# Three norms and the maxima of an attention moved in a two-block transformer kernel: order, waits, warming matmuls and PSUM banks

## The chip, the cores and the metric

The kernel runs on the 8 cores of one Trainium2 chip, each with its own program data and none talking to another. The metric is the device time of the slowest core in microseconds, as the median of several runs.

## The reference

The input x is (2, 1024, 256) in float32. Two blocks follow each other.

```
# block 0 (T = 1024, D = 256), t = cond
mod   = t @ Wm + bm                       # six vectors: shift, scale, gate, twice
a_y   = s5(ln(y) * (1 + scale_a) + shift_a)      # diagonal complex scan over T, 64 states, plus D_diag * u
y     = y + gate_a * a_y
cond  = t @ Wc + bc                       # scale_c, shift_c
y_mod = (ln(y) * (1 + scale_c) + shift_c) * (1 + scale_ff) + shift_ff
y     = y + gate_ff * (gelu(y_mod @ W1 + b1) @ W2 + b2)      # hidden width 1024
# block 1 (16 heads of 16)
x_mod = rms(x) * (1 + scale_msa) + shift_msa
q, k, v = split(x_mod @ qkv_w);  q, k = rope(rms(q, lnq_w)), rope(rms(k, lnk_w))
x = x + gate_msa * (softmax(q k^T / 4) v @ proj_w + proj_b)
h = rms(x) * (1 + scale_mlp) + shift_mlp
x = x + gate_mlp * (silu(h @ w1_w) * (h @ w3_w) @ w2_w)      # width 704
```

The output has the shape of x.

## The kernel before, in words

A core takes one of the 2 sequences and a quarter (256) of its 1024 tokens as its own. It computes block 0 and the keys and values for all 1024 tokens, in four chunks of 256, and the queries, the attention output and the last feed-forward for its own 256. Chunk 1 in the kernel's numbering is always the core's own. Each engine has a program written out by hand, and they meet at counting semaphores; there is no scheduler. The order of the calls in a block (`@block.tensor`, `@block.vector`, `@block.scalar`, `@block.gpsimd`, `@block.sync`) is the order of the work.

**Norms.** DVE takes the sums (`norm_stats`, L756), POOL raises to the power -1/2 (`rstd`, L557), DVE applies (`norm_apply`, L776), TensorE transposes into T_BANK (`norm_T`, matmuls at L1513), ACT writes the columns out with scale and shift (L1283). There are such norms for s5 (four chunks), ff (four), k (four) and the last mlp. A norm's rstd stands in POOL's own order.

**Front.** The modulation vectors are products with one column (`vectors`, matmuls at L1529). The s5 stage runs per chunk: s5_in (L1544), a scan on DVE (L845 to L853), a one-column product that carries the state (L1551), s5_direct (L1558) and s5_out (L1567). Warming matmuls on zeros (`keep_warm`, L1523) stand at places given by WARM_S5 and the like. DVE's `take_mods(6, 14, ...)` and the four operations behind it make the scale and shift of the ff norms (semaphore scal_set, second count). POOL's `low_of` (L593, operations at L598) splits the weights: w1_lo = w1 - w1_hi, then w2_lo.

**Feed-forward.** A float32 product is made of three in a shorter format, with high and low parts of both sides. `hidden_first` (L1571) makes the hidden units of chunk 0 in one product, in four pairs of column groups, `hidden(c, lo, hi)` (L1583) those of chunks 1 to 3; ACT applies gelu (L1358) and makes the high part (L1366), DVE the low part (`part_h`, L991). `ff_out(c, j)` (L1599, matmuls at L1607) makes the output from 8 slices for each of two token tiles, 48 matmuls a chunk. `ff_residual` (L812, operations L815 and L820) adds it. `unit(u)` (L1611) makes key and value rows of a chunk, or the query rows (u = 2), with matmuls at L1624. Each unit then goes through sums, root, `qk_scale` (L1072), a rotation shared by POOL (`rotate`, L676 and L678) and DVE, and a split into bf16 parts (`qk_split`, `mid_part`, `low_part`).

**Attention.** Four groups of four heads, eight blocks of 128 keys each: 32 blocks. TensorE makes scores (L1789), ACT the exponential (L1487), TensorE the product with the values (`p_v`, L1801), two blocks later, into an accumulator: bank 4 for groups 0 and 2, bank 5 for groups 1 and 3, of each only the first 256 columns. Beside that goes a stream made by `plan_stream` (L407): 64 maxima of scores (TensorE L1748 into a bank, DVE L1165 out of it), for each group a shift (DVE `shift_split`, L1176 to L1182, TensorE `shift_T`, L1757 with its transpose at L1759, DVE `shift_copy`, L1186), and for each group an output (`out_T`, L1772 with transposes at L1775, DVE `attn_out`). Entries of the stream use banks in turn, and each waits until the entry that last used its bank was read (bank_used). In the 32 blocks those are banks 6 and 7. The first 24 maxima stand ahead of block 0; RATE = 2 gives each of blocks 0 to 19 two. A block's first entry stands between its scores and p_v, the others behind p_v.

## Time and profile before

| what | value |
|---|---|
| median of 3 runs | 233.75 us (233.59 to 234.09) |
| the profiled execution | 233.88 us |
| its span, slowest core (core 0) | 232.1 us |
| spans of the 8 cores | 227.6 to 232.1 us |
| TensorE matmul busy | 207.8 us, 90% of the span |
| DVE busy | 164.1 us, 71% |
| ACT busy | 112.1 us, 48% |
| POOL busy | 71.2 us, 31% |

The span runs from the first to the last instruction of a core; the execution's time is longer by what lies around it (1.78 us here). Busy times of engines overlap. TensorE's busy time says where it had a matmul in flight, not how fast that ran: the granted clock is a row of its own. Times in the rows are microseconds from the span's start.

### The profile page before, as it was taken

The numbers are of one execution on the slowest core, as the hardware profiler recorded it, in microseconds if no ns is written. First come the engines' busy times: TensorE is split into PE (matmuls) and PEld (weight loads), VectorE is DVE, ScalarE is ACT, GpSimd is POOL, SyncE is SP. The second block draws the span as 40 slices with busy tenths as digits, with TensorE's granted clock in tenths as the row PEclk, the third lists the DMA queues.
The fourth block names the chain that finished last, engine by engine and source line by source line (L and its number), as shares of the span: only waits on it lengthen the run. The fifth ranks groups of instructions, "written<-read, shape, count | busy, mean of one in ns | idle before, by whom it ended". The sixth has DMA issues, their size and how long they took to land.

```text
span 232.1 us, 3796 instructions; the slowest of 8 cores (227.6 to 232.1 us)
## 1 busy us (share of the span) xinstructions
PE 207.8 (90%) x1401; PEld 146.3 (63%) x1401; DVE 164.1 (71%) x385; ACT 112.1 (48%) x184; POOL 71.2 (31%) x104
## 2 busy tenths in 40 slices
PE   8799799599689999999699778797898999999995
PEld 3487699489589869879668323433343444534994
DVE  4958979948742667878896879899888887504312
ACT  6161952225611762862584631515565667853210
POOL 3152011907989535414754163105000000001000
PEclk9959999889979999999799999999999999999999
DMA  5999970000000000027009047091000000000001
GB/s 96 268 280 336 315 268 30 3 0 1 1 1 3 0 0 3 0 45 138 0 0 181 1 89 96 2 311 62 0 3 0 1 3 1 3 1 0 3 0 45
DMA packets 19314, 15.04 MB, mean 65 GB/s; under 512 B 13216, under 2 KB 16736, under 8 KB 19296
## 3 DMA queue, kind: packets, MB, share of 16 engines
q1 hardware_dynamic: 19296, 14.80, 24.3%
q8 instruction: 11, 0.18, 0.3%
q14 instruction: 7, 0.06, 0.1%
HBM read 11.38 MB, written 0.26 MB: 50 GB/s over the span
## 4 chain that ended last, share of the span: by engine, by line
PE 32%; issue 27%; DVE 16%; POOL 14%; DMA 6%; ACT 2%; SPq 1%; POOLq 0%; DVEq 0%; ACTq 0%
PE P L1624 7%; PE P L1607 5%; PE P L1595 4%; DMA s_buf<-in_L_cond_w_w 4%; DMA work<-in_L_cond_Wm 3%; PE P L1902 2%; POOL w_lo L598 2%; PE P L1513 2%; POOL nrm L565 2%; POOL s_buf L678 2%; PE P L1544 2%; POOL s_buf L613 1%; PE P L1580 1%; PE P L1529 1%; PE P L1892 1%
## 5 line engine op out<-in xcount | busy, mean ns | idle before, releaser
L1165 DVE TENSOR_REDUCE pmax<-P 128x1 f32<-128x512 f32 x64 | 41.7, 687 | 7.0 <-PE P L1748 6.9
L1487 ACT ACTIVATE s_buf<-P 128x1024 f32<-128x1024 f32 x32 | 32.6, 1023 | 16.6 <-PE P L1789 16.1
L1523 PE MATMUL P<-zeros_bf 128*128 128x512 bf16 x96 | 26.0, 402 | 2.0 <-DVE s_buf L1078 1.0
L1748 PE MATMUL P<-work,q_st 96*128 96x512 bf16 x64 | 23.4, 384 | 4.0 <-DVE pmax L1165 2.3
L565 POOL TENSOR_TENSOR nrm<-nrm,minus_half 128x2 f32<-128x2 f32 x13 | 10.3, 794 | 54.4 <-DVE nrm L767 53.8
L1358 ACT ACTIVATE s_buf<-P,small 128x256 f32<-128x256 f32 x32 | 13.4, 468 | 18.5 <-PE P L1580 9.8
L1801 PE MATMUL P<-s_buf,v_all 128*32 128x256 f32 x256 | 20.2, 391 | 0.1
L1607 PE MATMUL P<-w_hi,h_hi 128*128 128x256 f32 x64 | 19.5, 305 | 0.0
L1789 PE MATMUL P<-q_st,work 98*128 98x256 bf16 x128 | 19.4, 273 | 0.1
L1607 PE MATMUL P<-w_lo,h_hi 128*128 128x256 f32 x64 | 18.5, 289 | 0.0
L1607 PE MATMUL P<-w_hi,h_lo 128*128 128x256 f32 x64 | 18.5, 289 | 0.0
L1523 PEld LDWEIGHTS P<-zeros_bf 128*128 128x128 bf16 x96 | 9.5, 103 | 12.8 <-issue 2.3
L1366 ACT ACTIVATE h_hi<-s_buf 128x512 fp32r<-128x512 f32 x16 | 9.8, 628 | 15.8 <-PE P L1607 15.6
L1748 PEld LDWEIGHTS P<-work,q_st 96*128 96x128 bf16 x64 | 6.0, 96 | 17.5 <-DVE pmax L1165 12.4
L1624 PE MATMUL P<-w_qkv,u_k 128*128 128x512 f32 (+1 forms) x40 | 16.8, 562 | 0.3 <-ACT u_k L1283 0.3
L1789 PEld LDWEIGHTS P<-q_st,work 98*128 98x128 bf16 x128 | 11.6, 97 | 7.7 <-issue 2.9
L991 DVE TENSOR_TENSOR h_lo<-s_buf,h_hi 128x512 fp32r<-128x512 f32 x16 | 12.8, 815 | 1.9 <-ACT h_hi L1366 1.9
L563 POOL TENSOR_TENSOR nrm<-mv,epsilons 128x2 f32<-128x2 f32 x8 | 2.8, 347 | 35.7 <-DVE mv L774 35.7
L1607 PEld LDWEIGHTS P<-w_hi,h_hi 128*128 128x128 f32 x64 | 12.8, 200 | 0.5 <-issue 0.5
L1607 PEld LDWEIGHTS P<-w_lo,h_hi 128*128 128x128 f32 x64 | 12.7, 199 | 0.5 <-issue 0.5
L1595 PE MATMUL P<-u_hi,w_hi 128*128 128x256 f32 x48 | 10.9, 310 | 2.3 <-issue 2.2
L1283 ACT ACTIVATE u_k<-P,scal 128x256 f32<-128x256 f32 x12 | 6.1, 560 | 13.8 <-DVE scal L1014 7.2
(228 smaller groups left out, 460.2 us busy)
## 6 DMA issues: line engine op xcount, KB each, us to landing
v_all<-in_L_cond_W SPq DMA_DIRECT2D x2, 1024.0 KB, 17.3
work<-in_L_cond_adaln_w SPq DMA_DIRECT2D x1, 1536.0 KB, 23.8
s_buf<-in_L_cond_w_w SPq DMA_DIRECT2D x2, 704.0 KB, 7.0
work<-in_L_cond_Wm SPq DMA_DIRECT2D x1, 768.0 KB, 14.4
w_qkv<-in_L_cond_qkv_w SPq DMA_DIRECT2D x1, 768.0 KB, 12.0
s_buf<-in_L_cond_w_w SPq DMA_DIRECT2D x1, 640.0 KB, 8.5
x_tok<-in_x SPq DMA_DIRECT2D x2, 256.0 KB, 5.6
work<-in_L_cond_Wm SPq DMA_DIRECT2D x1, 512.0 KB, 6.3
```

Source lines behind the costliest of these rows:

```text
L565: g.tensor_tensor(out=nrm[:, z, 2, :], in0=nrm[:, z, 1, :], in1=minus_half[:, 0:OT], op=ALU.pow).then_inc(rstd_ready, 1)
L991: v.tensor_tensor(out=h_lo[:, m, :], in0=h_full[:, p % 2, :].rearrange("p (a n) -> p a n", a=2), in1=h_hi[:, m, :].bitcast(F32), op=SU).th ...
L1165: v.tensor_reduce(out=pmax[:, m, hd, t, half:half + 1], in_=bank, axis=AX.X, op=ALU.max).then_inc(bank_used, 1)
L1358: ins = a.activation(h_full[:, p % 2, z * CH:(z + 1) * CH], P23[:, p % 2 * BANK + z * CH:p % 2 * BANK + (z + 1) * CH], ACT.Gelu_apprx_tanh ...
L1487: a.activation(probs[:, b % (PV_LAG + 1), :], (P01, P23)[b % 2][:, :], ACT.Exp).then_inc(p_ready, 1)
L1523: mm(bank, zeros_bf[:, :], zeros_bf[:, :].unsqueeze(1).to_broadcast([P, BANK // P, P]), start=True, stop=True)
L1595: ins = mm(P23[:, at:at + CH], w[:, k, m * P:(m + 1) * P], u[c % 2][:, k, :], start=(i == 0 and k == 0), stop=(i == 2 and k == KD - 1))
L1607: ins = mm(FF_OUT[:, j * D:(j + 1) * D], h[:, k, tk], w[:, k, :], start=(k == 0 and i == 0), stop=(k == FC - 1 and i == 2))
L1624: ins = mm(unit_tile(u, j), lhs, w_qkv[:, k, cols], start=(k == 0), stop=(k == KD - 1))
L1748: return mm(bank, q_st[0:SP_ROWS, h, t * P:(t + 1) * P], k_st[0:SP_ROWS, h, half * BANK:(half + 1) * BANK], start=True, stop=True)
L1789: ins = mm((P01, P23)[b % 2][:, hd * OWN:(hd + 1) * OWN], k_st[0:ST_ROWS, h, t * P:(t + 1) * P], q_st[0:ST_ROWS, h, :], start=True, stop=True)
L1801: ins = mm(P45[32 * hd:32 * (hd + 1), (n % 2) * BANK:(n % 2) * BANK + OWN], v_all[:, t, QD * n + hd, :], probs[:, b % (PV_LAG + 1), hd * O ...
```

## The change

It has these parts. (1) SP issues the rest of w_mod and w_cond ahead of row_gate and w_ff1. (2) TensorE: the first four modulation vectors are made two and two, with 2 and 3 warming matmuls behind them (6 before); the 6 warming matmuls behind s5_in(1) go; the later vectors are spread over the s5 stage; 7 warming matmuls (WARM_FIRST) come in front of the transposes of norm ff 0; the transposes of norm ff 1 go in front of the gate rows; hidden(3) runs through all four pairs in front of norm k 2's transposes, and ff_out(3, 0) is cut in two around unit(3). (3) POOL: the split of w1 waits for scal_set 2, not z_ready 4; rstd of k 0 goes into the loop of the rotation tables; the memsets of the tails and of v_all go behind rstd ff 3 and add_bias(2). (4) DVE: ff_residual(3) goes in front of qk_scale(3). (5) ACT: ff_columns(1) goes in front of two gate copies and a spare copy; k_columns(2) goes behind gelu(3, 3). (6) Attention: blocks 0 to 5 get 1, 1, 2, 3, 3, 2 maxima; the shift of groups 1 and 2 comes one maximum behind the group's last, not two; shifts, and outputs 0 to 2, go to columns 256 and up of bank 4 or 5, the one whose accumulator is idle; the second projection goes from block 28 to 29.

```diff
+BLOCK_MAXIMA = (1, 1, 2, 3, 3, 2)
-SHIFT_LAG = (1, 2, 2)
+SHIFT_LAG = (1, 1, 1)
-WARM_S5 = (18, 6, 6)
+WARM_S5 = (18, 2, 3)
+WARM_FIRST = 7
-PROJ_AT = (24, 28)
+PROJ_AT = (24, 29)
...
-                    add(int(RATE * (b + 1)) - int(RATE * b))
+                    add(BLOCK_MAXIMA[b] if b < len(BLOCK_MAXIMA) else RATE)
...
+                    if kind in ("shift", "out") and arg < NQ - (kind == "out"):
+                        bank = 4 + arg % 2
+                    else:
+                        bank = 2 + turn % 2 if i == 0 else (6, 7, 4, 5)[turn % 4] if i == 1 else 6 + turn % 2 if kind == "max" or pos < last_max else 6
+                        turn += 1
...
+        def place_of(bank, kind):
+            return bank_of(bank)[:, OWN:] if kind in ("shift", "out") and bank in (4, 5) else bank_of(bank)
...
             d(x_tok[:, 2 * OT:, :], x_rows[:, 2 * OT:, :]).then_inc(ld_x, 16)
+            d(w_mod[:, :, 3 * D:], rows("L0_cond_Wm")[:, :, 3 * D:]).then_inc(ld_mods, 16)
+            d(w_cond, rows("L0_cond_Wc")).then_inc(ld_mods, 16)
             d(row_gate.rearrange("p a d -> p (a d)"), A["gate_bias"].partition_broadcast(P)).then_inc(ld_rows, 16)
             d(w_ff1, rows("L0_cond_W1")).then_inc(ld_w1, 16)
-            d(w_mod[:, :, 3 * D:], rows("L0_cond_Wm")[:, :, 3 * D:]).then_inc(ld_mods, 16)
-            d(w_cond, rows("L0_cond_Wc")).then_inc(ld_mods, 16)
...
             pool.wait_ge(w1_high, 1)
-            pool.wait_ge(z_ready, NCH)
+            pool.wait_ge(scal_set, 2)
             applied("ff", 0)
             low_of(w1_lo, w_ff1, w1_hi, w1_parted)
...
             for weights, lo, hi in ((lnq_w, NT, RT), (small[:, SMALL["lnk"]], 0, NT)):
+                if lo == 0:
+                    rstd("k", 0)
...
-            rstd("k", 0)
             rstd("ff", 3)
+            pool.wait_ge(s5_out_ready, NCH)
+            for z in range(2):
+                g.memset(slot_view(z)[:, :, SLOTS:, :], 1.0).then_inc(tails_set, 1)
             applied("ff", 3)
             add_bias(2)
+            pool.wait_ge(w1_parted, 1)
+            pool.wait_ge(w2_parted, 1)
+            pool.wait_ge(h_ready, HP)
+            g.memset(v_all[:, :, :, DH:2 * DH], 0.0).then_inc(v_ones_set, 1)
+            pool.wait_ge(v_ones_set, 1)
+            g.memset(v_all[:, :, :, DH:DH + 1], 1.0).then_inc(v_ones_set, 1)
             rotate(0)
...
             qk_sums(3)
+            ff_residual(3)
             qk_scale(3)
-            ff_residual(3)
...
             gelus(0, 2, HP)
-            spare_in(3)
+            ff_columns(1)
             act.wait_ge(gates_mm, 2)
             gate_in(2, P67[:, 0:D])
             gate_in(3, P67[:, D:2 * D])
-            ff_columns(1)
+            spare_in(3)
...
             gelu(3, 2)
-            k_columns(2)
             high(3, 2)
             gelu(3, 3)
+            k_columns(2)
...
-            vectors([(w_mod, condT, m) for m in range(4)], FF_OUT, 0).then_inc(mods_mm, 1)
+            vectors([(w_mod, condT, m) for m in range(2)], FF_OUT, 0)
             keep_warm(WARM_S5[1], S5_WARM)
+            vectors([(w_mod, condT, m) for m in range(2, 4)], FF_OUT, 2).then_inc(mods_mm, 1)
+            keep_warm(WARM_S5[2], S5_WARM)
...
             s5_in(1)
-            keep_warm(WARM_S5[2], S5_WARM)
             carry(1)
             norm_T("s5", 2)
+            s5_direct(1)
             pe.wait_ge(mods_used, 2)
-            s5_direct(1)
+            pe.wait_ge(ld_mods, 16 * 2)
+            vectors([(w_mod, condT, m) for m in range(6, 8)], P67[:, BANK:], 0)
             s5_in(2)
             carry(2)
+            vectors([(w_mod, condT, m) for m in range(8, 9)], P67[:, BANK:], 2)
             pe.wait_ge(cg_ready, 1)
             s5_out(0)
-            pe.wait_ge(ld_mods, 16 * 2)
-            vectors([(w_mod, condT, m) for m in range(6, 10)], P67[:, BANK:], 0)
+            vectors([(w_mod, condT, m) for m in range(9, 10)], P67[:, BANK:], 3)
+            vectors([(w_cond, condT, m) for m in range(1)], P67[:, BANK:], 4)
             norm_T("s5", 3)
             s5_out(1)
+            vectors([(w_cond, condT, m) for m in range(1, 2)], P67[:, BANK:], 5)
             s5_in(3)
-            vectors([(w_cond, condT, m) for m in range(2)], P67[:, BANK:], 4)
+            vectors([(w_cond, condT, m) for m in range(2, 4)], P67[:, BANK:], 6).then_inc(mods_mm, 1)
             s5_direct(2)
             carry(3)
-            vectors([(w_cond, condT, m) for m in range(2, 4)], P67[:, BANK:], 6).then_inc(mods_mm, 1)
             s5_out(2)
+            keep_warm(WARM_FIRST, P67[:, 0:BANK])
             norm_T("ff", 0)
...
             hidden_first(3, HP)
+            norm_T("ff", 1)
             pe.wait_ge(gates_copied, 1)
             gate_rows(P67[:, 0:D], w_ada, silu_b, 2)
             gate_rows(P67[:, D:2 * D], w_ada, silu_b, 5).then_inc(gates_mm, 1)
-            norm_T("ff", 1)
...
-            hidden(3, 1, 3)
+            hidden(3, 1, HP)
             norm_T("k", 2)
-            hidden(3, 3, HP)
+            ff_out(3, 0, range(HP))
             unit(3)
-            ff_out(3, 0)
+            ff_out(3, 0, range(HP, FC))
             ff_out(3, 1)
...
             def shift_T(bank, m):
                 pe.wait_ge(mstep, SHIFT_STEPS * (m + 1))
+                reach(pe, pv_copied, m - 1)
...
                 if t == 0:
                     reach(pe, pv_copied, n - 1)
-                    pe.wait_ge(bank_used, STREAM_FIRST)
+                    pe.wait_ge(bank_used, STREAM_AT["shift", n] + 1 if n > 0 else STREAM_FIRST)
...
-                        pe.wait_ge(pv_copied, NQ - 1 if b == PROJ_AT[1] else NQ - 2)
+                        if b == PROJ_AT[1]:
+                            pe.wait_ge(bank_used, STREAM_AT["out", NQ - 2] + 1)
```

## Rows read from the trace of the kernel before

**Rows 1.** The page's 40 slices of 5.8 us: granted TensorE clock in tenths.
```profile
PEclk9959999889979999999799999999999999999999
```

**Rows 2.** The list of the cores: span and mean granted TensorE clock.
```profile
core 0: 232.1 us, clock 0.963
...
core 3: 227.6 us, clock 0.985
```

**Rows 3.** Windows, core 0: length, busy time by engine, granted clock, DMA.
```profile
128.00:130.00 2.00, 1.04 (x10) 0.74 (x11) 1.18 (x5) 1.15 (x2) 0.69 (x1) 1.00 0.00 0
```

**Rows 4.** Timeline, core 0, TensorE, first and second hidden product: start, length, what, idle before.
```profile
44.69 3.44 PE L1580 MATMUL P<-u_k,v_all 128*128 128x256 f32 x8 [2.49 <-ACT u_k L1283]
...
50.77 1.89 PE L1580 MATMUL P<-u_k,v_all 128*128 128x256 f32 x8
```

**Rows 5.** Timeline, core 3, TensorE, the same two products.
```profile
41.96 1.97 PE L1580 MATMUL P<-u_k,v_all 128*128 128x256 f32 x8 [2.48 <-ACT u_k L1283]
...
46.36 1.89 PE L1580 MATMUL P<-u_k,v_all 128*128 128x256 f32 x8
```

**Rows 6.** Timeline, core 1, TensorE, the first of them.
```profile
42.02 3.25 PE L1580 MATMUL P<-u_k,v_all 128*128 128x256 f32 x8 [2.49 <-ACT u_k L1283]
```

**Rows 7.** Timeline, core 0, DVE and POOL, 40 to 44 us.
```profile
40.98 5.39 POOL L598 TENSOR_TENSOR w_lo<-v_all,w_hi 128x512 fp32r<-128x512 f32 x4 [2.33 <-DVE xn L787]
...
41.12 1.15 DVE L745 SCALAR_TENSOR_TENSOR scal<-mods 128x2 f32<-128x2 f32 x1
...
42.19 0.15 DVE L741 TENSOR_TENSOR scal<-mods 128x2 f32<-128x2 f32 x1
42.37 1.12 DVE L1014 TENSOR_TENSOR scal<-scal,mods 128x2 f32<-128x2 f32 x1
```

**Rows 8.** Timeline, core 0, TensorE: six warming matmuls, sixteen of the vectors.
```profile
22.01 1.46 PE L1523 MATMUL P<-zeros_bf 128*128 128x512 bf16 x6
...
30.43 1.84 PE L1529 MATMUL P<-small,work 128*128 128x1 f32 x16
```

**Rows 9.** Timeline, core 0, ACT and TensorE, 61 to 64 us.
```profile
61.13 0.71 ACT L1294 ACTIVATE spare<-x_tok,small 128x512 f32<-128x512 f32 x1
...
61.74 0.64 ACT L1335 ACTIVATE gate<-P 128x256 f32<-128x256 f32 x2
...
64.05 0.48 PE L1595 MATMUL P<-u_hi,w_hi 128*128 128x256 f32 x2 [2.20 <-issue]
```

**Rows 10.** Timeline, core 0, POOL, DVE and TensorE, 75 to 79 us.
```profile
75.65 1.81 POOL L664 MEMSET v_all<- 128x2048 f32 x1
...
76.02 0.68 DVE L991 TENSOR_TENSOR h_lo<-s_buf,h_hi 128x512 fp32r<-128x512 f32 x1
...
78.97 0.63 PE L1513 MATMUL P<-ident,xn 128*128 128x128 f32 x4 [0.52 <-DVE xn L785]
```

**Rows 11.** Timeline, core 0, TensorE at norm k 2, POOL at norm k 3.
```profile
112.95 0.78 PE L1513 MATMUL P<-ident,xn 128*128 128x128 f32 x4 [1.93 <-DVE xn L785]
...
128.16 0.69 POOL L565 TENSOR_TENSOR nrm<-nrm,minus_half 128x2 f32<-128x2 f32 x1 [2.19 <-DVE nrm L767]
```

**Rows 12.** Timeline, core 0, DVE and TensorE, in the attention.
```profile
156.09 5.51 DVE L1165 TENSOR_REDUCE pmax<-P 128x1 f32<-128x512 f32 x9 [0.43 <-PE P L1748]
...
165.51 0.22 PE L1759 MATMUL P<-ident_bf,shifts 128*16 128x128 bf16 x1 [0.65 <-DVE pmax L1165]
...
167.22 0.60 PE L1789 MATMUL P<-q_st,work 98*128 98x256 bf16 x4
...
178.87 0.22 PE L1759 MATMUL P<-ident_bf,shifts 128*16 128x128 bf16 x1 [0.65 <-DVE pmax L1165]
...
179.46 0.44 PE L1775 MATMUL P<-ident,pv_sb 128*128 128x128 f32 x2 [0.38 <-DVE pmax L1165]
...
191.51 0.44 PE L1775 MATMUL P<-ident,pv_sb 128*128 128x128 f32 x2 [0.35 <-DVE pmax L1165]
```

**Rows 13.** Window, core 0, 18 to 44 us: columns as in rows 3.
```profile
18.00:44.00 26.00, 22.63 (x143) 19.65 (x142) 23.81 (x62) 11.51 (x20) 5.88 (x10) 1.00 0.62 204
```

More of the change, by code:

```diff
@@ L437, in plan_stream @@
             blocks.append([("out", NQ - 1)])
-            planned, last, pos = [], {}, 0
+            planned, last, pos, turn = [], {}, 0, 0
             last_max = max(i for i, e in enumerate(e for entries in blocks for e in entries) if e[0] == "max")
@@ L442, in plan_stream @@
                 for kind, arg in entries:
-                    bank = 2 + pos % 2 if i == 0 else (6, 7, 4, 5)[pos % 4] if i == 1 else 6 + pos % 2 if kind == "max" or pos < last_max else 6
+                    if kind in ("shift", "out") and arg < NQ - (kind == "out"):
[3 more added lines that the diff above has]
+                        turn += 1
                     planned[-1].append((pos, kind, arg, bank, last.get(bank, -1)))
@@ L655, in _ @@
             pool.wait_ge(rope_w, 1)
-            pool.wait_ge(s5_out_ready, NCH)
-            for z in range(2):
-                g.memset(slot_view(z)[:, :, SLOTS:, :], 1.0).then_inc(tails_set, 1)
-            pool.wait_ge(w1_parted, 1)
-            pool.wait_ge(w2_parted, 1)
-            pool.wait_ge(h_ready, HP)
-            g.memset(v_all[:, :, :, DH:2 * DH], 0.0).then_inc(v_ones_set, 1)
-            pool.wait_ge(v_ones_set, 1)
-            g.memset(v_all[:, :, :, DH:DH + 1], 1.0).then_inc(v_ones_set, 1)
             def rotate(u):
@@ L1213, in stream @@
                     dve.wait_ge(bank_ready, pos + 1)
-                    {"max": take_max, "shift": shift_copy, "out": attn_out, "part": part_copy}[kind](bank_of(bank), pos, i)
+                    {"max": take_max, "shift": shift_copy, "out": attn_out, "part": part_copy}[kind](place_of(bank, kind), pos, i)
             early = STREAM[0]
@@ L1597, in hidden, with ff_out @@
                     ins.then_inc(h_ready, 1)
-            def ff_out(c, j):
+            def ff_out(c, j, ks=range(FC)):
                 if j == 0:
@@ L1602, in ff_out @@
                 tk = slice(j * P, (j + 1) * P)
-                for k in range(FC):
+                for k in ks:
                     if j == 0 and k % 2 == 0:
@@ L1607, in ff_out @@
                         ins = mm(FF_OUT[:, j * D:(j + 1) * D], h[:, k, tk], w[:, k, :], start=(k == 0 and i == 0), stop=(k == FC - 1 and i == 2))
-                if j == OT - 1:
+                if j == OT - 1 and FC - 1 in ks:
                     ins.then_inc(ff_out_ready, 1)
@@ L1780, in stream @@
                     reach(pe, bank_used, before + 1)
-                    {"max": max_scores, "shift": shift_T, "out": out_T, "part": part_T}[kind](bank_of(bank), arg).then_inc(bank_ready, 1)
+                    {"max": max_scores, "shift": shift_T, "out": out_T, "part": part_T}[kind](place_of(bank, kind), arg).then_inc(bank_ready, 1)
             def scores(n, t):
```

## The prediction

> **What bounds the kernel now.** I read four views, in this order. The page's 40 slices show TensorE busy nearly throughout, and a granted clock below full in a few slices, down to 5 tenths in the third (11.6 to 17.4 us) [rows 1]: the engine that sets the pace also loses time to its own clock, which is either at 2.4 GHz or at half of it, 1.2. The list of the cores says who is last: core 0 at 232.1 us with a mean clock of 0.963, core 3 at 227.6 with 0.985 [rows 2]. The shorter span goes with the higher clock, so a clock fall is the unit in which this kernel's cores differ. A window shows what does not bring it down: from 128 to 130 us the clock stays at 1.00, although TensorE was busy for only 1.04 of 2 us [rows 3]. A wait of about 1 us is not enough, then, and in core 0 the falls after the first 20 us come behind waits of about 2 us or more: 2.49 us before 44.69 [rows 4], 2.20 us before 64.05, 1.93 us before 112.95 (both below). The timeline then says what those three waits are for, and these are the places that the change edits.
>
> A fall has a price that can be read by comparing cores. In core 0 the first hidden product of chunk 0 starts at 44.69 and the second at 50.77: 6.08 us [rows 4]. In core 3, which has no fall there, the same pair starts at 41.96 and 46.36: 4.40 us [rows 5]. One fall costs 1.68 us of matmul time. Core 1 starts the first product at 42.02 [rows 6], 2.67 us ahead of core 0: that is the price of the early fall in the third slice, which core 0 has and core 1 has not.
>
> **The change, part by part.**
>
> *Front.* DVE computes the feed-forward scale and shift just when POOL splits the w1 weights (from 40.98 us, four operations, 5.39 us), and two operations on 2 columns take 1.15 and 1.12 us [rows 7]. The one between them on the same 2 columns took 0.15 [rows 7]. POOL now waits for that scale and shift (scal_set) instead of z_ready, so each of the two loses about 1 us; the set is ready at about 41.6 instead of 43.5. What ends last is then TensorE's transposes of chunk 0, behind which ACT writes the columns. Ahead of them the modulation vectors are spread: 12 of the 32 one-column matmuls that stood behind the first s5_out move ahead of it, where TensorE waited for DVE and ACT. At 1.84 us for 16 that is 1.4 us less [rows 8]; I take 0.15 us off, as s5_out(0) itself starts that much later, and get 1.25. The seven WARM_FIRST matmuls cost 7 x 0.22 = 1.5 us (1.46 us for 6, at their start-to-start spacing) [rows 8]. So the transposes come 0.3 to 0.4 us later than now and end at 41.7; the first hidden product starts at 42.9, not 44.69: **1.75 us**. Its wait is gone, with warming matmuls in its place, and with it the fall: **1.7 us**. The six warming matmuls that go from behind s5_in(1) cost nothing here, since TensorE then waits for DVE anyway. Nor does SP's new order: the rest of w_mod and w_cond, which the spread vectors now want early, go ahead of row_gate and w_ff1. What hides it is that all four are read microseconds after they land; if that cover is gone, ACT's copy of w1 (w1_hi) is late, and s5_columns(3) behind it.
>
> The early fall is not repaired by my reading. Around it there are now 5 warming matmuls instead of 6, in two groups. I leave it in: bounds are 2.67 us of gain (it goes) and some loss (rivals).
>
> *Norm of chunk 1.* Its transposes and ACT's columns go ahead of the gate rows. ACT ran the spare copy (0.71 us) and two gate copies (0.64) first [rows 9], and TensorE waited 2.20 us until 64.05 [rows 9]. ACT now starts the columns at the end of the last high copy: **1.05 us** earlier (62.27 to about 61.2). The wait left is about 1.2 us, near the 1 us wait that brought no fall [rows 3], so the fall of 65.5 us goes too: **1.7 us**, the price taken from rows 4 and 5. The copies that are put back (gate, spare) are next read by POOL and DVE behind other work. Bounds: 0 and 1.7.
>
> *Key norm of chunk 0.* POOL's rstd waits behind the tables and three memsets. The norm's transposes start at 78.97 after waiting 0.52 us [rows 10]. With rstd inside the tables' loop the wait goes: **0.5 us**. Behind it on POOL stand the key half of the tables (read by rotate(0), some 15 us later), rstd ff 3 and the tails, for which SP's transposes wait; SP still has low_done ahead of it then, so nothing is lost. The v_all memset (1.81 us [rows 10]) now stands behind add_bias(2), beside DVE's square roots of unit 0. In the row of now a two-input operation of DVE started inside it and took 0.68 us, its usual time [rows 10], so I cost the new place at nothing. The Trainium skill's page "SBUF — State Buffer", section "Who interferes with whom", says that DVE's copy and tensor_scalar can hold or wait for the port pair that GpSimd uses, for the whole length of the other's instruction. By that rule a tensor_scalar there could wait up to the memset's length, and the sum would be about 0.5 us worse.
>
> *Chunk 3 and key norm 2.* TensorE waited 1.93 us until 112.95 and then had the fall [rows 11]. The hidden product of pair 3 now fills that wait and the first half of ff_out(3) stands between the norm and unit 3. TensorE alone would gain 1.4 us of wait and 1.7 us of clock. But the next thing is late: DVE's split of unit 2 and POOL's low part behind it are not moved, ACT's key columns now stand behind gelu(3, 3), and rstd of key norm 3, at 128.16 now [rows 11], gets rotate(3) in front of it, whose input qk_scale(3) now stands behind the residual. Bounds: 0 and 3.1 us. I take **0.85**, from what stands in rstd's way: the residual 1.6 us earlier, less what is left of the rotation.
>
> *Attention.* DVE is saturated at its start: nine maxima in 5.51 us without a gap [rows 12]. TensorE is held at the banks, and scores(6) starts at 167.22. With one maximum in blocks 0 and 1, scores(2) no longer queues behind four of them; the maxima owed come in blocks 3 and 4 at 3 each, where DVE's 0.2 us of slack per block is used up. Followed block by block I get scores(6) at 166.4: **0.8 us**. In this stretch the transposed shift waited 0.65 us [rows 12] for a bank read by a maximum; that is part of the 0.8. In block 12 the shift starts at 178.87 after a bank wait of 0.65, and the output transposes at 179.46 after one of 0.38 [rows 12]. In the idle accumulator's bank the shift starts when DVE's split is done, at about 178.3, and the output follows its maximum at once. That is 0.57 + 0.38, less 0.1 for the maximum that now stands between them: **0.85**. The output transposes at 191.51 waited 0.35 [rows 12]: **0.35**. The two new waits (pv_copied in shift_T, bank_used in p_v) are for events over 1 us old; behind the second stand p_v and then the next block's scores. PROJ_AT moves one projection by a block: nothing.
>
> **Sum.** 1.75 + 1.7 + 1.05 + 1.7 + 0.5 + 0.85 + 0.8 + 0.85 + 0.35 = 9.55 us. Profiled span 232.1 - 9.55 = 222.55; its execution took 233.88, 1.78 beyond its span, hence 224.3. The median shown, 233.75, is 0.13 lower: 224.2. About 0.2% is what a measurement here can tell from no change.
>
> **Rivals.**
>
> *The early fall goes as well.* For it: vectors and warming matmuls alternate, so the stretch with only one-column matmuls is halved. Against: fewer warming matmuls. 224.2 - 2.67 = 221.5. Chance 0.13.
>
> *Falls stay or move.* The removed six warming matmuls leave TensorE waiting about 2 us for DVE near 19 to 24 us in cores without the early fall, and the 1.2 us wait behind the gate rows may still bring one. One or two falls of 1.7 us: 225.9 to 227.6. For it: every wait of 1.9 us or more in core 0 past 20 us had a fall. Against: the last core has the early fall, and there its wait is shorter. Chance 0.24.
>
> *DVE gives back what attention gains.* Maxima 3 and 3 could hold TensorE longer than the first two blocks freed, and the k stage may stay bound by DVE: 2.0 and 0.85 us fall away: 227.0. Chance 0.09.
>
> *Slower.* Without the six warming matmuls the clock, once down at 11 us, finds no dense stretch until the first hidden product. Eight matmuls took 3.44 us in core 0 where most of them met the half clock, 1.97 in core 3 [rows 4, 5], so 1.75 times as long. TensorE is busy 22.6 of 26 us from 18 to 44 us [rows 13], 1.5 of it warming [rows 8]: 21.1 x 0.75 = 16 us more, less 3.4 us of idle: 224.2 + 12.6 = 236.8. It decides where more than 9.5 us is lost this way. Against: s5_in, s5_direct and s5_out stay, and the clock came back before the six. Chance 0.03.
>
> *It does not do what it says*: the scale and shift are no later than now because of POOL, and all waits find other owners: 233.7. Chance 0.03.
>
> **Numbers.** My forecast has 0.48, with its own range 222.8 to 225.4. The range of 8 in 10 reaches down to the early fall's going with 0.5 us beside it, and up to two staying falls with the 0.85 us of the k stage lost beside them: 221.0 to 228.5. Faster 0.94, same 0.02, slower 0.04 (the slower rival, and a third of the last; the rest of the last is the 0.02).
>
> **What would show it.** Right: the two 2-column operations at about 0.2 us; no fall between 40 and 70 us; u_hi(1) ready about 1 us after the gate rows; no 0.65 us bank wait before a shift. Wrong: 0.50 windows that remain at these places, or maxima whose backlog holds scores(5) and scores(6) at the old distance from scores(0).

## The result, and the profile after

Median of 6 runs 227.65 us (225.64 to 237.49), beside 233.35 us (231.85 to 234.09) for six runs of the kernel before: ratio 0.9743, 95% interval 0.9689 to 0.9797. That is faster, and inside the range of 221.0 to 228.5, but 3.4 us above the 224.2 that was forecast. The profiled execution took 228.41 us at a span of 226.6. (The ratio leaves out the disturbed run of 237.49 us; the median of the other five is 227.18, 3.0 us above the forecast.)

Below, a "fall" is a stretch in which TensorE's granted clock is at half, the "early fall" the one near 11 us. The list of the cores of the kernel after shows where the distance to the forecast is:

```profile
core 2: 223.0 us, clock 0.983
...
core 4: 222.0 us, clock 1.000
...
core 7: 226.6 us, clock 0.977
```

Core 4 ran at full clock from end to end, which no core of the kernel before did. Core 7 alone sets the time, 4.6 us behind it. The timeline of core 7's TensorE (start, length, what, idle before) begins where the six warming matmuls stood:

```profile
21.44 0.67 PE L1523 MATMUL P<-ident,xn 128*128 128x128 f32 x4 [2.39 <-DVE xn L797]
...
22.84 1.71 PE L1539 MATMUL P<-small,work 128*128 128x1 f32 x8
24.41 3.76 PE L1554 MATMUL P<-u_s,s_buf 128*128 128x256 f32 x8
...
29.10 3.76 PE L1577 MATMUL P<-s_buf 128*128 128x256 f32 x8
```

and its windows (length, busy time of PE, PEld, DVE, ACT, POOL, granted clock, DMA share, GB/s):

```profile
22.83:26.20 3.37, 3.37 (x14) 3.07 (x13) 3.20 (x6) 3.31 (x8) 0.00 (x0) 0.50 1.01 321
26.20:29.70 3.50, 3.50 (x13) 3.00 (x12) 1.50 (x6) 1.43 (x1) 0.89 (x2) 0.50 1.06 395
29.70:33.07 3.37, 3.37 (x11) 2.74 (x9) 0.17 (x1) 0.00 (x0) 0.00 (x0) 0.50 0.69 126
33.07:36.00 2.93, 2.93 (x21) 2.71 (x21) 2.79 (x5) 1.60 (x4) 0.00 (x0) 1.00 0.75 208
```

Behind a wait of 2.39 us the clock is at half (1.2 GHz) for 10.2 us. Cores 0, 1, 3, 4 and 6 have the same wait (2.38 to 2.40 us) and no fall, so the wait does not decide it. The first hidden product starts at 45.16 in core 7, at 40.71 in core 0 and at 41.61 in core 2, which had the early fall:

```profile
45.16 1.10 PE L1590 MATMUL P<-u_k,v_all 128*128 128x256 f32 x4 [0.37 <-ACT u_k L1293]
```
```profile
40.71 1.53 PE L1590 MATMUL P<-u_k,v_all 128*128 128x256 f32 x6 [0.37 <-ACT u_k L1293]
```
```profile
41.61 1.75 PE L1590 MATMUL P<-u_k,v_all 128*128 128x256 f32 x7 [0.37 <-ACT u_k L1293]
```

So the new fall is worth 4.45 us. The early one costs 0.9 instead of 2.67 [rows 4, 6]: in core 2 the same wait is 1.16 us instead of 2.38, so it takes up 1.2. The falls near 43, 65 and 113 us are gone from all eight cores. What answers to [rows 7], core 0's DVE:

```profile
39.07 0.16 DVE L755 SCALAR_TENSOR_TENSOR scal<-mods 128x2 f32<-128x2 f32 x1
39.15 0.15 DVE L751 TENSOR_TENSOR scal<-mods 128x2 f32<-128x2 f32 x1
39.33 0.16 DVE L1024 TENSOR_TENSOR scal<-scal,mods 128x2 f32<-128x2 f32 x1
```

Two operations that took 1.15 and 1.12 us take 0.16 each. A new delay shows in core 4, POOL and DVE at the new place of the v_all memset, and the transposes of key norm 1 on TensorE:

```profile
76.56 1.80 POOL L699 MEMSET v_all<- 128x2048 f32 x1
```
```profile
77.05 1.35 DVE L1057 TENSOR_SCALAR qvar<-qsum 128x32 f32<-128x32 f32 x1
```
```profile
86.92 0.63 PE L1523 MATMUL P<-ident,xn 128*128 128x128 f32 x4 [0.82 <-DVE xn L795]
```

The tensor_scalar, 0.18 us in the kernel before, ends at 78.40, just behind the memset (78.36). The attention of core 4, TensorE:

```profile
155.91 0.22 PE L1775 MATMUL P<-ident_bf,shifts 128*16 128x128 bf16 x1 [0.82 <-DVE shifts L1192]
...
168.92 0.22 PE L1775 MATMUL P<-ident_bf,shifts 128*16 128x128 bf16 x1 [0.42 <-issue]
...
169.58 0.44 PE L1791 MATMUL P<-ident,pv_sb 128*128 128x128 f32 x2
```

The first shift waits 0.82 us for DVE's split where it waited 0.65 for a bank [rows 12]; only the owner of the wait has changed.

By stages (core 3 or 1 before, core 4 after): first hidden product to hidden(1, 0) 17.7 to 16.5 us; hidden(1, 0) to unit(0) 16.8 to 14.8; unit(0) to the transposes of key norm 2 **32.1 to 32.9**; those to key norm 3's 17.1 to 16.2; first scores to the last norm's transposes 56.9 to 55.8. The second and the fourth of these hold a fall before and none after. Only one core of the kernel before, core 7, had no fall in the fourth, behind the same wait:

```profile
110.08 0.63 PE L1513 MATMUL P<-ident,xn 128*128 128x128 f32 x4 [1.93 <-DVE xn L785]
...
126.36 0.63 PE L1513 MATMUL P<-ident,xn 128*128 128x128 f32 x4 [0.47 <-DVE xn L785]
```

That is 16.3 us from key norm 2 to 3, as good as the 16.2 of the kernel after: the wait of 1.93 us cost nothing there, only the fall did.

### The profile page after: what moved, and what is told of

Read it like the earlier page. It is cut to its first block, busy times and chain, and to the rows that moved or that the text cites. A ratio compares the mean times of both kernels' runs of the same rounds, so it can differ in the third digit from the quotient of the medians.

```text
span 226.6 us, 3797 instructions; the slowest of 8 cores (221.6 to 226.6 us)
## 1 busy us (share of the span) xinstructions
PE 205.8 (91%) x1401; PEld 143.8 (63%) x1401; DVE 165.2 (73%) x385; ACT 111.9 (49%) x184; POOL 74.0 (33%) x104
## 4 chain that ended last, share of the span: by engine, by line
PE 34%; issue 26%; DVE 20%; POOL 7%; DMA 6%; ACT 4%; SPq 1%; POOLq 0%; ACTq 0%; DVEq 0%
PE P L1577 4%; PE P L1539 3%; PE P L1590 3%; PE P L1605 3%; PE P L1634 3%; DMA s_buf<-in_L_cond_w_w 3%; POOL s_buf L680 3%; PE P L1617 3%; PE P L1554 2%; PE P L1919 2%; DMA work<-s_buf 2%; DVE prm L747 2%; PE P L1523 2%; POOL s_buf L623 2%; DVE s_buf L1112 1%
## 5 line engine op out<-in xcount | busy, mean ns | idle before, releaser
L1497 ACT ACTIVATE s_buf<-P 128x1024 f32<-128x1024 f32 x32 | 32.6, 1024 | 15.6 <-PE P L1805 15.4
L1533 PE MATMUL P<-zeros_bf 128*128 128x512 bf16 x96 | 26.7, 409 | 2.0 <-DVE s_buf L1088 1.0
L1368 ACT ACTIVATE s_buf<-P,small 128x256 f32<-128x256 f32 x32 | 13.4, 470 | 14.5 <-PE P L1590 8.1
L1805 PE MATMUL P<-q_st,work 98*128 98x256 bf16 x128 | 19.4, 273 | 0.4 <-ACT s_buf L1497 0.2
L1634 PE MATMUL P<-w_qkv,u_k 128*128 128x512 f32 (+1 forms) x40 | 16.5, 555 | 0.9 <-ACT u_k L1293 0.9
L1376 ACT ACTIVATE h_hi<-s_buf 128x512 fp32r<-128x512 f32 x16 | 9.9, 629 | 14.8 <-PE P L1617 14.6
L1763 PEld LDWEIGHTS P<-work,q_st 96*128 96x128 bf16 x64 | 6.0, 96 | 16.2 <-DVE pmax L1175 11.4
L608 POOL TENSOR_TENSOR w_lo<-v_all,w_hi 128x512 fp32r<-128x512 f32 x8 | 11.7, 1492 | 3.9 <-DVE scal L1024 3.0
L1523 PE MATMUL P<-ident,xn 128*128 128x128 f32 x52 | 8.1, 278 | 5.1 <-DVE xn L795 2.6
L1617 PEld LDWEIGHTS P<-w_hi,h_hi 128*128 128x128 f32 x64 | 12.3, 192 | 0.5 <-issue 0.5
L573 POOL TENSOR_TENSOR nrm<-mv,epsilons 128x2 f32<-128x2 f32 x8 | 2.3, 285 | 30.8 <-DVE mv L784 30.8
```

The source lines that it names most:

```text
L608: ins = g.tensor_tensor(out=lo[:, k, n], in0=w[:, k, n], in1=hi[:, k, n].bitcast(F32), op=SU)
L1368: ins = a.activation(h_full[:, p % 2, z * CH:(z + 1) * CH], P23[:, p % 2 * BANK + z * CH:p % 2 * BANK + (z + 1) * CH], ACT.Gelu_apprx_tanh ...
L1497: a.activation(probs[:, b % (PV_LAG + 1), :], (P01, P23)[b % 2][:, :], ACT.Exp).then_inc(p_ready, 1)
L1523: ins = nc.tensor.transpose(T_BANK[:, k * CH + j * P:k * CH + (j + 1) * P], src[:, j, k * P:(k + 1) * P], ident[:, :])
L1533: mm(bank, zeros_bf[:, :], zeros_bf[:, :].unsqueeze(1).to_broadcast([P, BANK // P, P]), start=True, stop=True)
L1617: ins = mm(FF_OUT[:, j * D:(j + 1) * D], h[:, k, tk], w[:, k, :], start=(k == 0 and i == 0), stop=(k == FC - 1 and i == 2))
```

## The experiments

Beside the ratio to the kernel before, each run lists span and mean clock of every core, and two numbers from the timed runs are used below: the median span of cores at a clock of 0.999 or more ("full-clock cores": 221.7 us in the kernel after, 15 of 40) and the mean over runs of the slowest core's span (225.5 us there). The first shows what order is worth, the second adds what the falls take. Between kernels measured on different chips a difference of some tenths in the first may be the chip's.

**The six warming matmuls put back** into the kernel after.

```diff
             s5_in(1)
+            keep_warm(6, S5_WARM)
             carry(1)
```

> The kernel after, with the six warming matmuls put back behind s5_in(1). Theory (the long wait of 2.4 us for DVE's normalized tokens of chunk 2, which the six left behind, brings the fall at 22.8 us of the slowest core): in every core TensorE's wait there is about 1 us again, no core has a fall between 19 and 34 us, the slowest core is one with an early fall or none, its span 222.0 to 223.2 instead of 226.6, the time 223.8 to 224.9. The matmuls lie in a wait and cost nothing in the cores without a fall. Rival 1 (that fall comes from the vectors and warming matmuls re-spread ahead of 12 us, or from the chip, whatever is put there): the fall near 22.8 us appears again in some core, time about 227.5. Rival 2 (the six stand on the path): cores at full clock go from 222.0 to 223.3.

226.23 us, where 223.8 to 224.9 was expected; ratio 0.9687 (0.9649 to 0.9724). This interval overlaps that of the kernel after, so the time alone does not show what the six are worth. Core 0, TensorE:

```profile
18.59 1.46 PE L1533 MATMUL P<-zeros_bf 128*128 128x512 bf16 x6
...
21.25 0.67 PE L1523 MATMUL P<-ident,xn 128*128 128x128 f32 x4 [1.09 <-DVE xn L797]
```

The wait is 1.09 us and no core has a fall between 19 and 34 us. Full-clock cores stay at 221.7: the six cost them nothing. But the slowest core, core 6, had 224.8, not 222.0 to 223.2. It had the early fall, from 11.15 to 17.98 us, and with the wait filled nothing takes that up any more: its first hidden product is 2.0 us late. Another 1.0 us was lost before the first scores, behind a fall of 6.8 us:

```profile
120.38:127.21 6.83, 6.37 (x24) 3.64 (x23) 5.46 (x11) 4.27 (x6) 1.47 (x3) 0.50 0.01 4
```

Core 7 had the early fall too:

```profile
42.16 1.97 PE L1590 MATMUL P<-u_k,v_all 128*128 128x256 f32 x8 [0.37 <-ACT u_k L1293]
```

That is 2.1 us behind the 40.1 of core 0. Rival 2 holds for such cores alone (core 2 of the kernel after is at 41.61). The mean of the slowest core went from 225.5 to 224.3 us. Five of the eight cores had a fall near 120 us, in a stretch of waits of 0.5 to 1.2 us; those of 3.4 us cost 0 to 0.5 us up to the first scores.

**The six alone taken out** of the kernel before.

```diff
-            keep_warm(WARM_S5[2], S5_WARM)
             carry(1)
```

> The kernel before, with only the six warming matmuls behind s5_in(1) taken out. Theory (a wait over 2 us brings the fall there): in cores without the early fall a fall near 22 us appears, of up to 10 us length, and a first hidden product 1 to 4.5 us later than 42.0; cores with the early fall stay as they are, since their wait is about 1.3 us. The slowest core gets up to 2 us longer: 233.5 to 236. Rival 1 (the six are idle cover and nothing more): no new fall, 233.4 as before. Rival 2 (the slower case of the prediction: half clock through the whole S5 stage): above 240.

Ratio 0.9999 (0.9962 to 1.0035). Four of eight cores had a fall near 22 us, none of the other four, one of which had an early fall. Windows of core 0:

```profile
19.00:22.04 3.04, 1.13 (x9) 0.96 (x8) 2.83 (x18) 0.92 (x3) 0.92 (x3) 1.00 1.02 302
22.04:25.46 3.42, 3.42 (x14) 3.08 (x13) 3.20 (x6) 3.37 (x8) 0.00 (x0) 0.50 1.03 344
25.46:30.00 4.54, 4.54 (x31) 4.19 (x31) 3.37 (x9) 2.29 (x3) 0.89 (x2) 1.00 0.97 288
```

The fall is there, as the theory says, but 3.4 us long, and the first hidden product comes at 42.6 to 43.0 instead of 42.0. The wait alone makes a cheap fall; the 10 us need something else of the change.

All profiles together say the same of the cause. Eleven of them are of kernels with the six in place: none of their 88 cores had a fall between 19 and 34 us. Three are of kernels without (the kernel after, this one and the next): 10 of their 24 cores had one.

**Vectors back** at their old places, in the kernel after.

```diff
-            vectors([(w_mod, condT, m) for m in range(6, 8)], P67[:, BANK:], 0)
             s5_in(2)
             carry(2)
-            vectors([(w_mod, condT, m) for m in range(8, 9)], P67[:, BANK:], 2)
             pe.wait_ge(cg_ready, 1)
             s5_out(0)
-            vectors([(w_mod, condT, m) for m in range(9, 10)], P67[:, BANK:], 3)
+            vectors([(w_mod, condT, m) for m in range(6, 10)], P67[:, BANK:], 0)
...
```

> The kernel after (six warming matmuls still out), with the modulation vectors from s5_in(2) on at their old places instead of spread. Theory (the wait of 2.4 us at 19 to 21.5 us brings a fall, and the one-column vectors that follow it make it last; the spreading gives nothing to the first hidden product, which waits for DVE): the wait stays, falls near 22 us still appear in some cores, 3.4 us long instead of 10.2, first hidden product in those cores at most 1 us late, and cores at full clock as with the kernel after (first hidden product 40.1 to 40.7, spans 221.7); mean of the slowest core's span 0.5 to 1.5 us less than the 225.5 of the kernel after. Forecast of the prediction (spreading worth 1.25 us): full-clock cores up to 1.25 us longer. Rival (length and place of the fall have nothing to do with the vectors): a fall of 10 us again in some core, time as the kernel after.

Ratio 0.9735 (0.9706 to 0.9764). Five of eight cores had a fall near 22 us, each of 3.4 us; core 3:

```profile
21.35:24.77 3.42, 3.38 (x14) 3.30 (x15) 3.21 (x7) 3.37 (x10) 0.00 (x0) 0.50 1.06 308
24.77:30.00 5.23, 5.23 (x35) 4.82 (x34) 4.04 (x10) 2.84 (x3) 0.89 (x2) 1.00 1.01 294
```

One of 48 core spans had a mean clock of 0.977 or less; in the kernel after 8 of 40 had. That fits the theory that the spread one-column products let the fall last; one long fall was seen in a trace, so its length there is not shown beyond that. The mean of the slowest core's span is 225.4 us, as in the kernel after, not 0.5 to 1.5 less. The other half of the theory fell: full-clock cores are at 223.0, not 221.7. Spreading is worth 1.3 us, as the prediction's 1.25 had it, **when** the seven WARM_FIRST matmuls stand in front of the norm; the slowest core lies 2.4 us above the full-clock cores here and 3.8 us in the kernel after, so the falls took about that much less.

**Without WARM_FIRST**, in the kernel with the six back and the zeros early (below).

```diff
-WARM_FIRST = 7
+WARM_FIRST = 0
```

> The kernel with the six put back and the zeros set early, without the seven warming matmuls ahead of the norm of chunk 0. Theory (they stand in a wait for DVE's normalized tokens, so they cost nothing, and with the vectors spread they alone keep that wait from growing to 1.5 us or more): first hidden product at the same time, and in some cores a fall near 38 to 43 us, worth 1 to 2 us there; mean span of the cores 0.5 to 1.5 us longer. Forecast of the prediction (they cost 1.5 us ahead of transposes that TensorE ends last): without them first hidden product up to 1.5 us earlier. Rival (they do nothing): no difference in either.

The rival held: core 1's first hidden product starts at 40.16, that of the kernel with the seven at 40.1, and no core had a fall between 20 and 70 us. TensorE only waits 1.07 us for DVE in their place:

```profile
38.04 0.67 PE L1521 MATMUL P<-ident,xn 128*128 128x128 f32 x4 [1.07 <-DVE xn L795]
```

Ratio 0.9607 (0.958 to 0.9633), of three runs.

**POOL's wait alone**, in the kernel before.

```diff
-            pool.wait_ge(z_ready, NCH)
+            pool.wait_ge(scal_set, 2)
             applied("ff", 0)
```

> The kernel before with one wait changed: POOL starts the low part of w1 behind scal_set instead of z_ready. Theory (by the trace after, DVE's normalized tokens of chunk 0 come at the same time in both kernels, and the first hidden product is 1.9 us earlier because the scale and shift are; the spread vectors and the seven warming matmuls give nothing by themselves): the three operations on 2 columns take 0.15 to 0.2 us, the first hidden product starts at 40.1 instead of 42.0 at full clock, its wait falls from 2.5 to 0.6 us and the fall near 43 us goes in most cores: 3.0 to 3.6 us, ratio 0.984 to 0.987. Forecast of the prediction (TensorE's transposes end last): about 1 us of the start, with or without the fall's 1.7: ratio 0.988 to 0.996. Rival (POOL's later low part makes w1_parted late and is paid back at hidden(1, 0)): the start is early and hidden(1, 0) no earlier than before, ratio 0.997 to 1.0.

229.85 us, ratio 0.9826 (0.9803 to 0.9849): 4.1 us, the largest of the pieces tried alone. Core 0, DVE and TensorE:

```profile
38.55 0.16 DVE L745 SCALAR_TENSOR_TENSOR scal<-mods 128x2 f32<-128x2 f32 x1
...
38.81 0.16 DVE L1014 TENSOR_TENSOR scal<-scal,mods 128x2 f32<-128x2 f32 x1
```
```profile
40.17 1.10 PE L1580 MATMUL P<-u_k,v_all 128*128 128x256 f32 x4 [0.55 <-ACT u_k L1283]
```

The first hidden product is 1.85 us earlier than in [rows 6], its wait is 0.55 instead of 2.49 us, and no core has a fall between 41 and 48 us. One changed wait gives all that the front gained at equal clock; the spread vectors and the seven warming matmuls cancel. Behind it the next late thing shows already. Cores 0, 1 and 4 kept full clock at hidden(1, 0), and then waited 2.33 to 2.36 us at key norm 0, where they had a fall instead. Core 0:

```profile
73.20 0.63 PE L1513 MATMUL P<-ident,xn 128*128 128x128 f32 x4 [2.36 <-DVE xn L785]
```

**Norm of chunk 1 first**, on top of the last.

```diff
             gelus(0, 2, HP)
-            spare_in(3)
+            ff_columns(1)
...
             hidden_first(3, HP)
+            norm_T("ff", 1)
             pe.wait_ge(gates_copied, 1)
```

> The last kernel, and also the norm of chunk 1 ahead of the gate rows on TensorE and ACT's columns of it ahead of its gate and spare copies. Theory and forecast alike: 1.05 us of order and 1.7 us of a fall near 63 us that goes, so 2.7 us less than the last kernel at equal clock elsewhere, ratio to before 0.972 to 0.976. Rival (the fall goes elsewhere, since the wait for u_hi of 1 us is still there): 1.1 us less, ratio 0.979 to 0.982.

Ratio 1.0006 (0.9975 to 1.0038): by the ratio the 4 us are lost again, which neither case expected. hidden(1, 0) does start 1.3 us earlier (56.6 against 57.9) and its fall is gone. But key norm 0 then is the wait. Core 0, TensorE, POOL:

```profile
74.02 0.83 PE L1513 MATMUL P<-ident,xn 128*128 128x128 f32 x4 [4.63 <-DVE xn L785]
```
```profile
68.93 1.84 POOL L660 MEMSET s_buf<- 128x1024 bf16 x2
70.71 1.81 POOL L664 MEMSET v_all<- 128x2048 f32 x1
72.57 0.31 POOL L666 MEMSET v_all<- 128x128 f32 x1
72.77 0.72 POOL L565 TENSOR_TENSOR nrm<-nrm,minus_half 128x2 f32<-128x2 f32 x1
```

4.63 us instead of 0.52 [rows 10] and of the 2.36 above, with a fall beside it in every core, and unit(0) at 77.1 to 77.5 where the last kernel had 74.6 to 76.0 (without the one core that has the early fall). POOL's rstd, at 72.77, is 0.8 us later than in the last kernel, since the operations on the rotation tables ahead of it took up to 0.76 us where they took 0.31. Part of the loss is not the order's: cores 4 to 7 ran at lower clocks in these runs than in those of the last kernel. Over cores 0 to 3 alone the slowest is at 230.3 us in the mean, 227.2 in the last kernel and 231.7 before, so 3.1 of 4.5 us are lost. That the order of norm 1 pays once rstd stands ahead of the memsets is what the kernel after suggests; the two were not run alone.

**Zeros of v_all early**, on top of the six put back.

```diff
             add_bias(1)
+            g.memset(v_all[:, :, :, DH:2 * DH], 0.0).then_inc(v_ones_set, 1)
...
+            rstd("k", 0)
             pool.wait_ge(rope_trig, 2)
```

> As the run with the six put back, and with the zeros of v_all set right behind add_bias(1), ahead of the tables, with rstd of key norm 0 behind them, instead of behind add_bias(2) beside DVE's roots of unit 0. Theory (DVE's tensor_scalar that took 1.35 us at 77.05 waits for POOL's memset at 76.56, and this makes the 0.82 us wait of the transposes of key norm 1 at 86.92): the tensor_scalar takes about 0.2 us, the wait of these transposes falls below 0.1 us, and spans are 0.7 to 1.2 us shorter than with the six put back alone, at equal clock. Rival 1 (the 0.82 us comes from POOL, whose rotate(0) and rstd stand ahead): the tensor_scalar is short and the wait stays, gain under 0.2 us. Rival 2 (the memset in its new place meets other operations of DVE and delays the transposes of key norm 0): the gain is given back there, 0 or a loss of up to 1 us.

225.4 us, ratio 0.966 (0.9622 to 0.9697); full-clock cores 220.9, 0.8 less. unit(0) to key norm 2 is 32.3 us (32.9 without). Core 3, TensorE, DVE:

```profile
85.78 0.63 PE L1521 MATMUL P<-ident,xn 128*128 128x128 f32 x4 [0.21 <-DVE xn L793]
```
```profile
74.72 1.11 DVE L795 TENSOR_SCALAR xn<-x_tok,mv,nrm 128x256 f32<-128x256 f32 x1
...
76.52 0.73 DVE L1055 TENSOR_SCALAR qvar<-qsum 128x32 f32<-128x32 f32 x1
```

0.61 of the 0.82 us is gone. The tensor_scalar still takes 0.73, now beside POOL's add_bias(2), so the operation is not yet free.

**Two maxima in each block**, with the six put back.

```diff
-BLOCK_MAXIMA = (1, 1, 2, 3, 3, 2)
+BLOCK_MAXIMA = ()
```

> As the run with the six put back, and with two maxima in every attention block, as in the kernel before (transposed shifts and outputs stay in the idle accumulator's bank). Forecast of the prediction: the maxima 1, 1, 2, 3, 3, 2 are worth 0.8 us, so spans 0.8 us longer at equal clock. Theory by the trace of the kernel after (from the first to the seventh scores 10.03 us against 10.38 before; the shift now waits 0.82 us for DVE's split in place of 0.65 us for a bank): 0.1 to 0.4 us longer. Rival (DVE bound throughout that stretch, the order of the same sixteen maxima is worth nothing): no difference within 0.1 us.

Ratio 0.9647 (0.9606 to 0.9687); full-clock cores 221.8 against 221.7, and 55.9 against 55.8 us from first scores to the last norm. The rival held: the order of the maxima is worth less than 0.1 us. TensorE then waits 0.91 us for a bank in the first blocks and 0.47 at the shift; with 1, 1, 2, 3, 3, 2 it waits 0.24 and 0.82. So DVE sets the pace of the stretch.

**The old banks**, in the kernel with the zeros early.

```diff
-                    if kind in ("shift", "out") and arg < NQ - (kind == "out"):
-                        bank = 4 + arg % 2
...
```

> The kernel with the six put back and the zeros set early, and with transposed shifts and outputs again in the banks of the maxima (the maxima of each block stay 1, 1, 2, 3, 3, 2). Forecast of the prediction: 0.85 and 0.35 us, and part of 0.8, so 1.2 to 1.6 us longer at equal clock (full-clock cores at 222.1 to 222.5 instead of 220.9). Theory by the traces: 1.0 us, all that attention gained (0.35 at the first shift, 0.4 to 0.5 at the second, 0.2 to 0.3 at the third). Rival (DVE sets the pace there and the banks only show it): under 0.3 us.

Ratio 0.9716 (0.9692 to 0.974) against 0.9607 for the kernel without WARM_FIRST, measured beside it; full-clock cores 221.8, against 220.9 for the kernel with the zeros early. First scores and the last norm's transposes, here (core 0):

```profile
146.80 0.39 PE L1799 MATMUL P<-q_st,work 98*128 98x256 bf16 x2
```
```profile
203.54 0.63 PE L1517 MATMUL P<-ident,xn 128*128 128x128 f32 x4 [0.55 <-DVE xn L789]
```

and with the new banks (core 1 of the run without WARM_FIRST):

```profile
146.79 0.39 PE L1804 MATMUL P<-q_st,work 98*128 98x256 bf16 x2
```
```profile
202.60 0.63 PE L1521 MATMUL P<-ident,xn 128*128 128x128 f32 x4 [0.55 <-DVE xn L793]
```

56.74 against 55.81 us: the banks are worth 0.9 us, nearly all of what attention gained. The rest of the distance between the two ratios (2.5 us) is falls and lower clocks in the slowest cores.

**The k stage undone**, in the kernel with the zeros early.

```diff
-            hidden(3, 1, HP)
+            hidden(3, 1, 3)
             norm_T("k", 2)
-            ff_out(3, 0, range(HP))
+            hidden(3, 3, HP)
             unit(3)
...
```

> The kernel with the six put back and the zeros set early, with the k stage's part of the change undone (hidden pair 3 of chunk 3 behind key norm 2, ff_out(3) whole behind unit 3, ACT's key columns ahead of high(3, 2), DVE's residual behind the key scaling). Forecast of the prediction: 0.85 us longer in all. Theory by the traces: 0.9 us longer between the transposes of key norm 2 and those of key norm 3 at equal clock, and a wait near 1.9 us with a fall near 105 us in most cores that costs nothing more (DVE, ACT and POOL behind it set the pace). Rival 1 (the fall's 1.7 us comes on top): 2.5 us longer. Rival 2 (later engines absorb all): same time.

Ratio 0.9639 (0.9612 to 0.9666). The wait is back, 2.15 us in core 4 and 2.16 in core 7, both of TensorE:

```profile
103.80 0.63 PE L1521 MATMUL P<-ident,xn 128*128 128x128 f32 x4 [2.15 <-DVE xn L793]
```
```profile
104.33 0.63 PE L1521 MATMUL P<-ident,xn 128*128 128x128 f32 x4 [2.16 <-DVE xn L793]
```

Core 4 has the fall and core 7 has not, in the same window:

```profile
105.06:108.47 3.41, 3.41 (x10) 2.13 (x9) 3.34 (x3) 2.51 (x6) 3.14 (x3) 0.50 0.00 0
```
```profile
105.06:108.47 3.41, 3.41 (x18) 2.21 (x17) 3.34 (x3) 2.90 (x6) 3.41 (x3) 1.00 0.00 0
```

From key norm 2 to 3 it is 17.1 us in core 4 and 16.2 in core 7, where the kernel without the edit has 16.2. So the order gives nothing at equal clock; its 0.9 us is what is left of the fall's 1.7. (Cores 0 to 3 waited only about 1.7 us, since their clock stood at 0.81 for 4.5 us before it and TensorE came later. Core 0:)

```profile
94.30:98.79 4.49, 4.49 (x36) 4.49 (x35) 3.91 (x14) 0.00 (x0) 0.06 (x1) 0.81 1.36 149
```

**All together**: the kernel after with the six back, zeros early, two maxima each, no WARM_FIRST.

> What the runs so far point to: the kernel after with the six warming matmuls put back, the zeros set early, two maxima in each block (no block of three, whose wait of 0.8 us had a fall behind it in single cores) and without the seven warming matmuls that did nothing. Theory: full-clock cores 220.9 to 221.2, slowest core 222.7 to 223.7, time 224.3 to 225.5, ratio 0.960 to 0.965; faster than the kernel after (0.974) by 1.0 to 1.4%. Rival (each piece only moves falls about, so the slowest of eight cores stays where it was): ratio 0.970 to 0.975.

224.77 us, ratio 0.9631 (0.9608 to 0.9655). This beats both kernels, the one after by 1.1%. The mean of the slowest core is 223.0 us instead of 225.5, with full-clock cores at 221.2: most of the gain is in the falls. Its core 5 had a fall at 150.25 us, in the first blocks, so that blocks of three maxima bring such falls is not borne out.

**With 22 early warming matmuls** instead of 18, on top of it.

> The last kernel with 22 instead of 18 warming matmuls ahead of the first vectors. Theory (early falls come in cores whose w_mod lands late, behind a wait of 1.3 to 1.6 us for it; four more matmuls fill 0.9 us of that): fewer cores with an early fall, slowest core 0 to 1 us less, cores whose w_mod lands early up to 0.5 us longer. Rival (the early fall comes from the one-column stretch behind that wait, filled or not): early falls as often, time the same or up to 0.5 us longer.

224.34 us, ratio 0.9628 (0.9603 to 0.9654), and again two of eight cores with an early fall. In core 5 w_mod landed in time and TensorE had not stopped ahead of the first vectors; the fall came at 13.20 all the same:

```profile
2.67 5.89 PE L1531 MATMUL P<-zeros_bf 128*128 128x512 bf16 x18
8.39 0.95 PE L1537 MATMUL P<-small,work 128*128 128x1 f32 x8
...
12.95 3.51 PE L1552 MATMUL P<-u_s,s_buf 128*128 128x256 f32 x8 [0.48 <-ACT u_s L1291]
```

The rival held. What would keep the clock up between 8 and 13 us was not found.

## Why the prediction came out as it did

The forecast gain of 9.55 us was for a core that keeps its early fall. Core 0 before, less the 2.67 us of that fall, is 229.4; core 4 after is 222.0: 7.4 us gained in place of 9.55, so 2.1 short. The slowest core carries a fall of 4.6 us in place of 2.67: 1.9 more. Together 4.0, the distance from 222.55 to 226.6. Nearly all of the 2.1 us is in three places: 1.0 in attention, 0.8 at the memset and 0.4 at the start of the first hidden product. The forecast's own range, 222.8 to 225.4, was missed; the wider one held because it allowed for falls that stay. What came is the rival "falls stay or move" (225.9 to 227.6, chance 0.24), by the mechanism it names, with one long fall for its one or two short ones.

- **"The six warming matmuls ... cost nothing here, since TensorE then waits for DVE anyway"** is the step that failed most. True of the time of the matmuls, false of the clock: they cut a wait of 2.4 us to 1.1. The same text had noted that waits of 1.9 us or more precede falls in core 0. The sum argued from core 0, whose early fall hides that wait; the rival quoted above saw it for the other cores, but the sum gave it nothing, though the slowest of eight cores sets the time.
- **"I cost the new place at nothing"** (v_all memset): it cost 0.8 us by the traces, and the run with the zeros early gave back 0.6 in the trace and 0.8 at full clock. The row relied on was a tensor_tensor of two inputs; beside the memset came a tensor_scalar, and that was held until the memset's end. The rule of the Trainium skill's "SBUF — State Buffer", section "Who interferes with whom", which would have made the sum 0.5 worse, is what this trace shows (1.35 us against 0.18).
- **Attention, 2.0 us**: measured 1.0, half of it. The 0.8 us for the maxima was the wrong term, the banks' 1.2 (0.85 and 0.35) nearly the right one at 0.9. Following blocks by TensorE's bank waits missed that DVE's split is late next.
- **Front, 1.75 us**: nearly right in size (1.9 us with POOL's wait alone; 1.3 in the profile of the kernel after), wrong in its owner. "What ends last is then TensorE's transposes" did not happen: they start on DVE's normalized tokens, at 38.04 in core 1 before and at 38.14 in the run with POOL's wait alone. The fall behind it was worth the 1.7 forecast: before, 19.4 us from the first hidden product to hidden(1, 0) in core 1 with it, 17.7 in core 3 without.
- **Norm of chunk 1, 1.05 and 1.7 us**: right in the whole change, 1.2 for the order and 1.5 for the fall. With POOL's wait alone, TensorE came from hidden(1, 0) to key norm 0 in 14.5 us in core 2, which had that fall, and in 13.0 in core 0, which had not.
- **Key norm 0, 0.5 us**: right as one term of the whole sum, wrong as the worth of the move. Without it the two earlier parts run into a wait of 4.63 us, and most of their gain is lost. What is late next should have been costed at the earlier arrival.
- **k stage, 0.85 us**: right in size (0.9), by luck: it is the fall, which the term did not count, and not the residual's place, on which it was built. Core 7 of the kernel before showed it, with the wait and without the fall.
- **"A wait of about 1 us is not enough"** was read from a window [rows 3] whose idle time is two waits, of 0.54 and 0.47 us. The conclusion stands all the same: a wait of 1.00 us at 139.41 in the same core had no fall behind it. And [rows 5] show a wait of 2.48 us without a fall, so the other side of the rule held for core 0 alone.
- **Early fall, 2.67 us kept**: it stayed, in other cores, at 0.9 us.

## What to carry to other kernels

When warming matmuls are taken out of a wait, price the wait that is left by its clock, on a core where nothing earlier hides it, and ask what follows it: in one core one-column products stood behind the wait, and the clock was at half for 10 us. Parts in series are not added by today's idle times: each is worth what the next late thing lets through, and one of them alone can lose what another had gained. With eight cores whose falls differ from run to run, compare cores at full clock to see what an order is worth, and the slowest core to see what the falls take.

## What the runs showed of the hardware

The same wait in the same kernel and execution had a fall beside it in some cores and not in others: in the kernel after, one of six cores that waited 2.38 to 2.40 us; in the kernel before, seven of eight at 2.48 to 2.49 us; 2.15 and 2.16 us in the k stage undone. The waits of 1.07 and 1.09 us had none. But in some cores falls came with no such wait before them: at 13.20 us behind a wait of 0.48, and near 120 us behind waits of 0.5 to 1.2. Falls lasted 3.4, 6.8 or 10.2 us. Another kind stands in 11 of the 14 profiles: two or four neighbouring cores at 0.81 of the clock for 3.9 to 15.6 us, most between 75 and 111 us, with TensorE busy nearly throughout; what brings it stays open. A tensor_scalar of DVE on 32 columns took 1.35 us beside POOL's memset, and one on 256 columns 1.11 us beside the memset of s_buf (two of them take 0.73 elsewhere), while the h_lo tensor_tensor beside the v_all memset took 0.68, its usual time [rows 10].
